# Norms of the keys from a split square: one fp32 pass becomes two fp32r passes, with a subtraction on VectorE

## The chip, the cores and the metric

The kernel runs on one core of a Trainium2 chip. The time is that of the device, in microseconds (us), the median of three runs. The inputs are fixed, so every run does the same work.

## The reference, cut to what matters

The program is two stages on a stream of shape 16 x 256 x 128 (batch, tokens, channels), float32. The first stage is one attention layer with a bias by position. The second stage, where the change is, has six layers, each of local attention with 16 heads of 64 and a gated feed-forward part:

```python
def attn_layer(x, Wqkv, qs, ksc, Wo):
    qkv = x @ Wqkv
    q, k, v = split into 16 heads of 64
    q = l2norm(q) * qs                  # l2norm(t) = t / max(norm(t), 1e-12)
    k = l2norm(k) * ksc
    q = q * cos * scale + rotate_half(q) * sin * scale
    k = k * cos / scale + rotate_half(k) * sin / scale
    out = local_attention(q, k, v)      # windows of 32, softmax over 64 keys
    return out @ Wo

for i in range(6):
    x = attn_layer(shift_tokens(x), ...) + x
    x = ffn_layer(shift_tokens(x), ...) + x   # layer norm, W1, GELU gate, W2
```

What the change touches is `norm(k)`: the sum over 64 channels of the squared keys, before the scale and the rotation.

## The kernel before, in words

Channels lie on the partitions, tokens along the free dimension. Two heads of 64 channels fill the 128 partitions, so a batch element (a "sequence") has eight steps, p = 0 to 7, and one layer has 16 sequences. The second stage is one long software pipeline of steps, written out by hand for each engine in a function `step`; each engine runs its instructions in the order of the code and waits on semaphores. Loops carry it over the layers.

In a step, TensorE first makes the queries and keys of two heads (L558 to L560: 128 x 512 in the PSUM bank QK, six fp32r passes, as weights and input are each split in a high part and a rest). Then come the scores of the pair two steps back (L571, L574), the transposes of the probabilities of an older pair (L584), at some p the values (L616 to L618), the output projection (L627) and the feed-forward matmuls (L594 to L600, L694 to L696, L659), the product of probabilities and values (L643, L646), and at the end of the step the norms: L678 sums the squared keys with the matrix of ones `blk` (fp32, 128 x 256), L680 the squared queries, two columns for each block of 128 tokens. Both write the bank NV. The next step's L558 stands behind them in TensorE's queue, and it overwrites QK.

VectorE multiplies QK by the cosines (L851) and shuffles it (L852), takes a reciprocal (L901), makes the unit keys from the norms of the step before (L912, L914; after the masked scores in some steps), makes masked scores and their maxima (L929, four times), and evacuates values (L877) and head outputs (L890). At the start of the next step it waits for a strip of scaled probabilities from GpSimd (L826), and at some p does feed-forward work (L939, L832, L833, L843) ahead of L851. ScalarE takes logarithm and exponential of the norms (L1048, L1054), copies the transposed probabilities (L1070), squares QK (L1075), and does the four exponentials (L1125). GpSimd multiplies by the sines (L1201), scales the probabilities of another pair (L1180, L1185), adds the rotated halves (L1212) and at p = 4, 6 and 7 does more (L1218, the shift L1169 and L1171, L1222).

In every second ("odd") sequence ScalarE loads the GELU table at p = 3 and the other one after it, and does the exponentials of that step only in p = 4. The code of VectorE and GpSimd then puts the reciprocal and the scaling late in p = 4 (`late`).

Names in rows: QY is the pair of banks QK and YY, TN the pair TT and NV, xs stands for xs2. The squares before:

```python
act.wait_ge(qkx_ready, G + 1 + FIRST)
act.wait_ge(n_done, G + FIRST)
a(sq[:, :], QK[:, :], ACT.Square).then_inc(sq_ready, 1)
```

Of the kernel before, what the change touches and what calls it, by code (L numbers as in the profile page):

```python
# [17 lines left out]
F32R = mybir.dt.float32r  # L18
ALU = mybir.AluOpType
ACT = mybir.ActivationFunctionType  # L20
AX = mybir.AxisListType.X

P = 128
B, T, D = 16, 256, 128
# [52 lines left out]
def sequence_kernel(nc, x, consts, toeplitz, hope_w, hope_v, attn_w, ffn_w, out):  # L77
    with ExitStack() as ctx:
        def sb(name, shape, dt=F32):
            return ctx.enter_context(nc.sbuf_tensor(name, shape, dt))  # L80

        def sem(name):
            return ctx.enter_context(nc.semaphore(name))
# [9 lines left out]
        causalb = sb("causalb", [P, S0W], BF16)  # L93
        mean_w = sb("mean_w", [P, P])
        eps = sb("eps", [P, 1])

        dev = sb("dev", [P, T])
        dsq = sb("dsq", [P, T])
# [32 lines left out]
        xr = sb("xr", [P, 2, T], F32R)  # L131
        cosw = sb("cosw", [P, 2 * T])
        sinw = sb("sinw", [P, 2 * T])
        sq = sb("sq", [P, 2 * T])
        qkc = sb("qkc", [P, 2, 2 * T])
        qkx = sb("qkx", [P, 2, 2 * T])
        qks = sb("qks", [P, 2, 2 * T])
# [31 lines left out]
        QK, YY = QY[:, 0, :], QY[:, 1, :]  # L169
        TT, NV = TN[:, 0, :], TN[:, 1, :]  # L170

        ident = cst[:, C_ID:C_ID + P]
        blk = cst[:, C_BLK:C_BLK + P]
# [46 lines left out]
        ptp_ready = sem("ptp_ready")  # L220
        rec_ready = sem("rec_ready")
        aot_ready = sem("aot_ready")
        xm_ready = sem("xm_ready")
        xs2_ready = sem("xs2_ready")
        fxn_ready = sem("fxn_ready")
        w1g_ready = sem("w1g_ready")
# [11 lines left out]
        vhigh_ready = sem("vhigh_ready")  # L238
        xh_ready = sem("xh_ready")
        sq_ready = sem("sq_ready")  # L240
        log2_ready = sem("log2_ready")
        rn_ready = sem("rn_ready")
        p_ready = sem("p_ready")
# [148 lines left out]
        def _(pe):  # L392
# [153 lines left out]
            def step(l, n, at, p, k0, k1, k2, k3, role, odd):  # L546
                G = n * NCH + p
                if k0:
                    w, qk = p * WCH, QK
                    if role == "first":  # L550
                        pe.wait_ge(low_ready, l * NCH + p + 1 + FIRST)
                    if p == 0:
                        pe.wait_ge(xr_ready, 2 * n + 2 + FIRST)
                    pe.wait_ge(sq_ready, G + FIRST)
                    for i in range(2):
                        c = w + i * P
                        o = qk[:, i * T:(i + 1) * T]
                        mm(o, wr[:, c:c + P], xh[:, odd, :], start=True, stop=False)  # L558
                        mm(o, wh[:, c:c + P], xr[:, odd, :], start=False, stop=False)  # L559
                        last = mm(o, wh[:, c:c + P], xh[:, odd, :], start=False, stop=True)  # L560
                    last.then_inc(qk_done, 1)
# [108 lines left out]
                                  wf[:, F_B:F_B + 1], start=True, stop=True)  # L670
                    last.then_inc(b1_done, 1)
                if k0:
                    pe.wait_ge(sq_ready, G + 1 + FIRST)
                    pe.wait_ge(kr_ready, G + FIRST)
                    pe.wait_ge(rq_ready, G + FIRST)
                    if role == "second" and p == 7:
                        pe.wait_ge(b1_ready, l + 1 + FIRST)
                    mm(NV[:, 0:T], blk, sq[:, T:2 * T], start=True, stop=True)  # L678
                    for t in range(TQ):
                        last = mm(NV[:, T + 2 * t:T + 2 * t + 2], sq[:, t * P:(t + 1) * P], cst[:, C_BLK:C_BLK + P:HD],  # L680
                                  start=True, stop=True)
                    last.then_inc(n_done, 1)
# [20 lines left out]
        def _(dve):  # L703
            v = nc.vector
            for own in (setup_ready, casts_ready, hbias_ready, ln_ready, k0_ready, v0_ready,
                        max0_ready, pt0_ready, rec0_ready, aot0_ready, x1_ready, tables_ready, clear_ready, v_ready,
                        qkc_ready, qkx_ready, kr_ready, rq_ready, max_ready, ptp_ready, rec_ready, aot_ready,
                        xm_ready, xs2_ready, fxn_ready, w1g_ready, b1_ready, fval_ready, xnew_ready, total_ready):
                dve.sem_inc(own, FIRST)

            def scale(dst, e):
# [9 lines left out]
            v.tensor_copy(identb[:, :], ident).then_inc(casts_ready, 1)  # L721
            v.tensor_copy(causalb[:, :], cst[:, C_CAUSAL:C_CAUSAL + S0W]).then_inc(casts_ready, 1)
            v.tensor_copy(identr[:, :], ident).then_inc(casts_ready, 1)
            dve.wait_ge(hope_in, 32)

            v.tensor_scalar(hbias[:, 0:4], hv[:, V_BQ:V_BQ + 4], HD0 ** -0.5, cst[:, C_ONE:C_ONE + 1],
# [83 lines left out]
            def step(l, n, at, p, k0, k1, k2, k3, role, odd):  # L810
# [46 lines left out]
                masked(G, p, k0, k1)  # L857
                if late:
                    unit(G, p, k0, k1)
                if role == "second" and p == 7:  # L860
                    dve.wait_ge(b1_done, l + 1 + FIRST)
                    v.tensor_tensor(b1g[:, :], NV[:, B1_AT:B1_AT + 2 * FC], wf[:, F_B1:F_B1 + 2 * FC], ALU.add)\
                        .then_inc(b1_ready, 1)
# [94 lines left out]
        def _(act):  # L958
            a = nc.scalar.activation
            for own in (dsq_ready, log_ready, rstd_ready, q0_ready, p0_ready, high_ready, vhigh_ready,  # L960
                        xh_ready, sq_ready, log2_ready, rn_ready, p_ready, pt_ready, fdsq_ready,
                        flog_ready, frstd_ready, nh_ready, w1h_ready, fgate_ready, fact_ready):
                act.sem_inc(own, FIRST)
            nc.scalar.preload_act_table_set("natural_log_exp_and_others")
# [77 lines left out]
            def step(l, n, at, p, k0, k1, k2, k3, role, odd):  # L1042
# [29 lines left out]
                if k0:  # L1072
                    act.wait_ge(qkx_ready, G + 1 + FIRST)
                    act.wait_ge(n_done, G + FIRST)
                    a(sq[:, :], QK[:, :], ACT.Square).then_inc(sq_ready, 1)  # L1075
                if k2 and p in (1, 2):
                    gate(n - 2, p, odd, k3)
                if turn:
# [317 lines left out]
```

## Time and profile before

| what | value |
|---|---|
| median of 3 runs | 4743.21 us (4741.79 to 4745.37) |
| the profiled execution | 4731.31 us, span 4729.5 us |
| TensorE matmul busy | 4506.5 us, 95%, 33712 instructions |
| TensorE weight loads | 3517.7 us, 74% |
| VectorE busy | 3590.9 us, 76% |
| ScalarE busy | 3450.1 us, 73% |
| GpSimd busy | 3706.0 us, 78% |
| mean granted clock of TensorE | 0.984 |

The span is the time between the first and the last instruction in the trace; the execution's own time holds a little more around it. A busy share is an average over steps that differ, so it does not say which engine another one waited for. That is read from the chain of work and from the timeline of single steps. Matmuls overlap in the records: of two matmul rows in a row, the distance of the starts is the time that one occupies the engine, and the duration of a row is longer than that. A group written "x2" or "x4" in the timeline merges neighbouring instructions; an fp32 matmul stands as two instructions.

### The profile page before, as it was taken

How to read it: one execution, taken by the hardware profiler on the slowest of the kernel's cores; microseconds unless marked ns; L12 is line 12 of the kernel's file. 1: busy time of each engine (PE TensorE's matmuls, PEld its weight loads, DVE VectorE, ACT ScalarE, POOL GpSimd, SP SyncE). 2: the span in 40 equal slices, each digit the busy share in tenths (PEclk: the TensorE clock that was granted, in tenths of full speed). 3: DMA queues.
4: the chain of work that ended last, by engine and by line, in shares of the span. 5: the costliest groups of instructions: out<-in, count | busy, mean ns of one | idle time of the engine just before them, and what ended most of it. 6: DMA issues, size and time to landing. Idle time of an engine off the chain costs nothing.

```text
span 4729.5 us, 120507 instructions
## 1 busy us (share of the span) xinstructions
PE 4506.5 (95%) x33712; PEld 3517.7 (74%) x33712; DVE 3590.9 (76%) x14136; ACT 3450.1 (73%) x11475; POOL 3706.0 (78%) x5602
## 2 busy tenths in 40 slices
PE   8999799999999999999999999999999999999997
PEld 5666577777777777777777777777777777777775
DVE  5666478778778787778787777787777877788876
ACT  4555477777777777777777777778777777777775
POOL 4444488888878888878888888888888888888885
PEclk9999799999999999999999999999999999999999
DMA  1000000000000000000000000000000000000000
GB/s 72 0 0 0 2 13 2 2 2 2 9 17 2 2 2 2 10 17 2 2 2 2 9 17 2 2 2 2 9 17 2 2 2 2 11 2 2 2 2 19
DMA packets 8896, 31.39 MB, mean 7 GB/s; under 512 B 704, under 2 KB 5568, under 8 KB 7232
## 3 DMA queue, kind: packets, MB, share of 16 engines
q1 hardware_dynamic: 8256, 23.92, 1.4%
q8 instruction: 272, 4.46, 0.4%
q14 instruction: 368, 3.01, 0.2%
HBM read 21.82 MB, written 2.10 MB: 5 GB/s over the span
## 4 chain that ended last, share of the span: by engine, by line
PE 50%; POOL 24%; issue 14%; DVE 7%; ACT 4%; DVEq 1%; POOLq 0%; DMA 0%; ACTq 0%; SPq 0%
POOL pp L1185 8%; POOL qkr L1212 7%; PE TN L584 5%; PE TN L678 4%; PE QY L627 4%; DVE qkx L852 4%; PE OO L643 4%; POOL qks L1201 3%; PE SS L571 3%; PE QY L558 3%; PE FF L659 3%; PE TN L680 3%; PE OO L522 2%; PE TN L505 2%; PE QY L559 2%
## 5 line engine op out<-in xcount | busy, mean ns | idle before, releaser
L1125 ACT ACTIVATE pp<-pp,nb 128x128 f32<-128x128 f32 (+1 forms) x3072 | 1235.6, 404 | 454.2 <-DVE nb L929 454.2
L1201 POOL TENSOR_TENSOR qks<-qkx,sinw 128x512 f32<-128x512 f32 x768 | 980.7, 1277 | 646.0 <-DVE qkx L852 632.5
L1212 POOL TENSOR_TENSOR qkr<-qkc,qks 128x512 f32<-128x512 f32 x768 | 982.5, 1279 | 3.9
L929 DVE CUSTOM_DVE_ANT_0 pp<-SS,cst,rq 128x128 f32<-128x128 f32 (+1 forms) x3072 | 938.7, 361 | 19.3 <-PE TN L584 10.2
L1185 POOL TENSOR_SCALAR pp<-pp,rec 128x160 f32<-128x160 f32 (+1 forms) x2304 | 861.6, 392 | 0.0
L1070 ACT ACTIVATE pt<-TN 128x512 f32<-128x512 f32 x768 | 457.4, 596 | 361.3 <-PE TN L584 356.6
L851 DVE TENSOR_TENSOR qkc<-QY,cosw 128x512 f32<-128x512 f32 x768 | 528.6, 688 | 165.6 <-PE QY L560 148.5
L826 DVE STREAM_TRANSPOSE pt<-pp 32x64 f32<-32x64 f32 x768 | 182.8, 238 | 571.3 <-POOL pp L1185 567.6
L1125 ACT ACTIVATION_READ_ACCUMULATOR pp<-pp,nb 128x1 f32 x3072 | 577.6, 188 | 0.0
L852 DVE STREAM_SHUFFLE qkx<-QY 128x512 f32<-128x512 f32 x768 | 563.8, 734 | 0.0
L1075 ACT ACTIVATE sq<-QY 128x512 f32<-128x512 f32 x768 | 456.0, 594 | 137.7 <-DVE qkx L852 137.4
L584 PE MATMUL TN<-cst,pp 128*128 128x128 f32 x3072 | 511.4, 290 | 32.7 <-POOL pp L1185 32.3
L558 PE MATMUL QY<-xh,wr 128*128 128x256 f32 x1536 | 501.6, 327 | 28.4 <-issue 19.2
L678 PE MATMUL TN<-sq,cst 128*128 128x256 f32 x1536 | 521.7, 421 | 4.8 <-ACT sq L1075 4.1
L680 PEld LDWEIGHTS TN<-cst,sq 128*128 128x128 f32 x3072 | 468.0, 193 | 40.8
L643 PE MATMUL OO<-pt,vs 128*64 128x160 f32 x3072 | 381.1, 327 | 87.2 <-ACT pt L1070 80.2
L584 PEld LDWEIGHTS TN<-cst,pp 128*128 128x128 f32 x3072 | 328.4, 144 | 172.9 <-issue 141.3
L559 PE MATMUL QY<-xr,wh 128*128 128x256 f32 x1536 | 436.0, 284 | 0.0
L560 PE MATMUL QY<-xh,wh 128*128 128x256 f32 x1536 | 435.7, 284 | 0.0
L643 PEld LDWEIGHTS OO<-pt,vs 128*64 128x64 f32 x3072 | 153.1, 136 | 374.9 <-ACT pt L1070 247.3
L627 PE MATMUL QY<-aot,wf 128*128 128x256 f32 x1536 | 398.1, 382 | 0.5 <-DVE aot L890 0.5
L680 PE MATMUL TN<-cst,sq 128*128 128x2 f32 x3072 | 389.2, 231 | 0.0
(154 smaller groups left out, 10751.8 us busy)
## 6 DMA issues: line engine op xcount, KB each, us to landing
wa<-in_attn_w SPq DMA_DIRECT2D x6, 1538.0 KB, 7.2
wf<-in_ffn_w SPq DMA_DIRECT2D x6, 512.0 KB, 3.7
wf<-in_ffn_w SPq DMA_DIRECT2D x6, 388.0 KB, 4.4
stream<-in_x SPq DMA_DIRECT2D x4, 512.0 KB, 12.3
out_y<-skip SPq DMA_DIRECT2D x4, 512.0 KB, 3.6
toep<-in_toeplitz SPq DMA_DIRECT2D x1, 1536.0 KB, 10.8
cst<-in_consts SPq DMA_DIRECT2D x1, 1296.5 KB, 7.5
wf<-in_ffn_w SPq DMA_DIRECT2D x6, 192.5 KB, 2.5
```

What stands on the lines that cost most here:

```text
L558: mm(o, wr[:, c:c + P], xh[:, odd, :], start=True, stop=False)
L584: last = nc.tensor.transpose(TT[:, k * P:(k + 1) * P], pp[:, p % 2, i, at_key:at_key + P], ident)
L627: last = mm(YY[:, 0:T], wf[:, F_O + c * P:F_O + (c + 1) * P], aot[:, 1 - odd, c, :], start=(c == 0), stop=(c == NCH - 1))
L643: mm(OO[i * HD:(i + 1) * HD, 0:KB], vs[:, 0, c, i, :], pt[:, par, i, 0, :], start=True, stop=False, skip_group_check=True)
L678: mm(NV[:, 0:T], blk, sq[:, T:2 * T], start=True, stop=True)
L680: last = mm(NV[:, T + 2 * t:T + 2 * t + 2], sq[:, t * P:(t + 1) * P], cst[:, C_BLK:C_BLK + P:HD], start=True, stop=True)
L852: v.stream_shuffle(qkx[:, p % 2, :], qk[:, :], SWAP).then_inc(qkx_ready, 1)
L929: last = v.tensor_tensor_reduce(pp[:, par, i, lo:hi], SS[:, i, lo:hi], cst[:, C_LOCAL + lo:C_LOCAL + hi], rq[:, par, k:k + 1], BIG, ALU.ad ...
L1125: last = a(pp[:, par, i, lo:hi], pp[:, par, i, lo:hi], ACT.Exp, bias=nb[:, par, k:k + 1], scale=-1.0, accum_out=psum[:, par, k:k + 1])
L1185: last = g.tensor_scalar(pp[:, par, i, lo:hi], pp[:, par, i, lo:hi], rec[:, par, k:k + 1], 1.0, ALU.mult, ALU.mult)
L1201: g.tensor_tensor(qks[:, p % 2, :], qkx[:, p % 2, :], sinw[:, :], ALU.mult).then_inc(qks_ready, 1)
L1212: g.tensor_tensor(qkr[:, par, :], qkc[:, par, :], qks[:, par, :], ALU.add).then_inc(qkr_ready, 1)
```

## The change

ScalarE no longer squares queries and keys in one instruction. It writes the squared keys rounded to fp32r into `sqh`, the squared queries in fp32 into `sq`, and squares the keys in place in PSUM. VectorE subtracts `sqh` from these exact squares and writes the rest, again as fp32r, into `sqr`. TensorE sums `sqh` and `sqr` in two fp32r passes with `blkr`, an fp32r copy of the matrix of ones, in place of one fp32 matmul. TensorE now waits for `sqr_ready` before the norms, and before it overwrites QK.

```diff
+        blkr = sb("blkr", [P, P], F32R)
-        sq = sb("sq", [P, 2 * T])
+        sq = sb("sq", [P, T])
+        sqh = sb("sqh", [P, T], F32R)
+        sqr = sb("sqr", [P, T], F32R)
...
# TensorE, start of a step and its end
-                    pe.wait_ge(sq_ready, G + FIRST)
+                    pe.wait_ge(sqr_ready, G + FIRST)
...
-                    pe.wait_ge(sq_ready, G + 1 + FIRST)
+                    pe.wait_ge(sqr_ready, G + 1 + FIRST)
                     pe.wait_ge(kr_ready, G + FIRST)
                     pe.wait_ge(rq_ready, G + FIRST)
...
-                    mm(NV[:, 0:T], blk, sq[:, T:2 * T], start=True, stop=True)
+                    mm(NV[:, 0:T], blkr[:, :], sqh[:, :], start=True, stop=False)
+                    mm(NV[:, 0:T], blkr[:, :], sqr[:, :], start=False, stop=True)
...
# VectorE, once at the start; then in each step, after the masked scores
+            v.tensor_copy(blkr[:, :], blk)
...
+                if k0:
+                    dve.wait_ge(sq_ready, G + 1 + FIRST)
+                    v.tensor_tensor(sqr[:, :], QK[:, T:2 * T], sqh[:, :], ALU.subtract).then_inc(sqr_ready, 1)
...
# ScalarE
-                    a(sq[:, :], QK[:, :], ACT.Square).then_inc(sq_ready, 1)
+                    a(sqh[:, :], QK[:, T:2 * T], ACT.Square).then_inc(sqh_ready, 1)
+                    a(sq[:, :], QK[:, 0:T], ACT.Square)
+                    act.wait_ge(sqh_ready, G + 1 + FIRST)
+                    a(QK[:, T:2 * T], QK[:, T:2 * T], ACT.Square).then_inc(sq_ready, 1)
```

VectorE's queue in a step p = 1 or 2, from the second half of the masked scores (the instructions written ISA) on, before:

```order
L929 ISA pp,nb<-SS,cst,rq 128x128
L929 ISA nb 128x1
L929 ISA pp,nb<-SS,cst,rq 128x160
L929 ISA nb 128x1
L890 COPY aot<-OO 128x256
L826 STREAM_TRANSPOSE pt<-pp 32x2x32
```

and now, where the same lines have the numbers L939, L900 and L833:

```order
L939 ISA pp,nb<-SS,cst,rq 128x128
L939 ISA nb 128x1
L939 ISA pp,nb<-SS,cst,rq 128x160
L939 ISA nb 128x1
L869 TENSOR_TENSOR sqr<-QY,sqh 128x256
L900 COPY aot<-OO 128x256
L833 STREAM_TRANSPOSE pt<-pp 32x2x32
```

Between the last masked score and the copy of the head outputs stands the subtraction.

ScalarE's queue from the copy of the transposed probabilities to the exponentials, before:

```order
L1070 ACTIVATE pt<-TN 128x4x128
L1073 REGISTER_ALU
L1075 ACTIVATE sq<-QY 128x512
L1125 ACTIVATE pp,psum<-pp,nb 128x128
L1125 ACTIVATE pp,psum<-pp,nb 128x160
L1125 ACTIVATE pp,psum<-pp,nb 128x128
```

and now, the exponentials being L1138:

```order
L1080 ACTIVATE pt<-TN 128x4x128
L1083 REGISTER_ALU
L1085 ACTIVATE sqh<-QY 128x256
L1086 ACTIVATE sq<-QY 128x256
L1088 ACTIVATE QY<-QY 128x256
L1138 ACTIVATE pp,psum<-pp,nb 128x128
L1138 ACTIVATE pp,psum<-pp,nb 128x160
L1138 ACTIVATE pp,psum<-pp,nb 128x128
```

One Square of 512 columns has become three of 256, ahead of the same exponentials.

TensorE's queue at the end of a step, where TN<-sq is the sum of the squares, before:

```order
L627 MATMUL QY<-aot,wf 128x256 x2
L643 MATMUL OO<-pt,vs 64x160 x2
L646 MATMUL OO<-pt,vs 64x128 x2
L673 REGISTER_ALU
L678 MATMUL TN<-sq,cst 128x256
L680 MATMUL TN<-cst,sq 128x2 x2
```

and now:

```order
L648 MATMUL OO<-pt,vs 64x160 x2
L651 MATMUL OO<-pt,vs 64x128 x2
L678 REGISTER_ALU
L683 MATMUL TN<-sqh,blkr 128x256
L684 MATMUL TN<-sqr,blkr 128x256
L686 MATMUL TN<-cst,sq 128x2 x2
```

One fp32 matmul has become two fp32r passes at the same place; nothing else has moved.

## Rows read from the trace of the kernel before

**Rows 1.** The page: busy time by engine, and the chain that ended last.
```profile
PE 4506.5 (95%) x33712; PEld 3517.7 (74%) x33712; DVE 3590.9 (76%) x14136; ACT 3450.1 (73%) x11475; POOL 3706.0 (78%) x5602
PE 50%; POOL 24%; issue 14%; DVE 7%; ACT 4%; DVEq 1%; POOLq 0%; DMA 0%; ACTq 0%; SPq 0%
```

**Rows 2.** Groups of the source line L851, the whole span: count, ns, first and last start.
```profile
L851 DVE TENSOR_TENSOR qkc<-QY,cosw x768: 678/691/693, 538.9 to 4674.9; 128x512 f32<-128x512 f32 x192
```

**Rows 3.** Timeline, VectorE, L851: start us, us, line, operands, [idle before].
```profile
2529.58 0.69 DVE L851 TENSOR_TENSOR qkc<-QY,cosw 128x512 f32<-128x512 f32 x1
2535.04 0.68 DVE L851 TENSOR_TENSOR qkc<-QY,cosw 128x512 f32<-128x512 f32 x1
2539.88 0.68 DVE L851 TENSOR_TENSOR qkc<-QY,cosw 128x512 f32<-128x512 f32 x1
2544.76 0.69 DVE L851 TENSOR_TENSOR qkc<-QY,cosw 128x512 f32<-128x512 f32 x1
2550.03 0.69 DVE L851 TENSOR_TENSOR qkc<-QY,cosw 128x512 f32<-128x512 f32 x1 [0.83 <-PE QY L560]
2555.37 0.69 DVE L851 TENSOR_TENSOR qkc<-QY,cosw 128x512 f32<-128x512 f32 x1
2561.07 0.69 DVE L851 TENSOR_TENSOR qkc<-QY,cosw 128x512 f32<-128x512 f32 x1
2565.54 0.69 DVE L851 TENSOR_TENSOR qkc<-QY,cosw 128x512 f32<-128x512 f32 x1
2571.15 0.69 DVE L851 TENSOR_TENSOR qkc<-QY,cosw 128x512 f32<-128x512 f32 x1
```

**Rows 4.** Timeline, all engines, inside the step p = 4.
```profile
2549.03 0.36 PE L558 MATMUL QY<-xh,wr 128*128 128x256 f32 x1
2551.81 0.59 ACT L1075 ACTIVATE sq<-QY 128x512 f32<-128x512 f32 x1
2552.88 0.69 DVE L877 COPY vs<-FF 128x512 f32<-128x512 f32 x1
2553.40 0.70 PE L678 MATMUL TN<-sq,cst 128*128 128x256 f32 x2
2553.94 0.50 PE L680 MATMUL TN<-cst,sq 128*128 128x2 f32 x4
2554.22 0.24 DVE L826 STREAM_TRANSPOSE pt<-pp 32x64 f32<-32x64 f32 x1 [0.27 <-POOL pp L1185]
2554.30 0.36 PE L558 MATMUL QY<-xh,wr 128*128 128x256 f32 x1
```

**Rows 5.** Timeline, VectorE to TensorE, at the end of p = 0.
```profile
2534.64 0.48 DVE L939 TENSOR_SCALAR fval<-FF,b1g 128x256 f32<-128x256 f32 x1 [0.53 <-ACT fgate L1134]
2535.17 0.38 PE L694 MATMUL FF<-nh,w1r 128*128 128x256 f32 x1
2535.39 0.28 PE L695 MATMUL FF<-nr,w1h 128*128 128x256 f32 x1
2535.51 0.28 PE L696 MATMUL FF<-nh,w1h 128*128 128x256 f32 x1
```

**Rows 6.** Groups by line and shape, whole span: count, busy us, mean ns.
```profile
L870 DVE TENSOR_TENSOR stream<-QY,stream 128x256 f32<-128x256 f32 x96 | 40.1, 418 | 0.0
L1090 ACT ACTIVATE dsq<-FF 128x256 f32<-128x256 f32 x96 | 34.8, 362 | 5.6 <-PE FF L659 5.6
```

**Rows 7.** Timeline, ScalarE, two reads of PSUM in a row.
```profile
2524.08 0.37 ACT L1048 ACTIVATE lg<-TN 128x260 f32<-128x260 f32 x1
2524.35 0.46 ACT L1051 ACTIVATE logv<-FF,eps 128x256 f32<-128x256 f32 x1
```

**Rows 8.** Timeline, VectorE, the strip at the end of p = 7.
```profile
2570.88 0.24 DVE L826 STREAM_TRANSPOSE pt<-pp 32x64 f32<-32x64 f32 x1 [1.15 <-POOL pp L1185]
```

**Rows 9.** Timeline, VectorE, L851 at both ends of a GELU sequence's p = 4.
```profile
2507.11 0.69 DVE L851 TENSOR_TENSOR qkc<-QY,cosw 128x512 f32<-128x512 f32 x1 [0.85 <-PE QY L560]
2514.05 0.69 DVE L851 TENSOR_TENSOR qkc<-QY,cosw 128x512 f32<-128x512 f32 x1
```

More of the change, by code:

```diff
@@ L222, in sequence_kernel @@
         aot_ready = sem("aot_ready")
+        sqr_ready = sem("sqr_ready")
         xm_ready = sem("xm_ready")
@@ L240, in sequence_kernel @@
         sq_ready = sem("sq_ready")
+        sqh_ready = sem("sqh_ready")
         log2_ready = sem("log2_ready")
@@ L707, in _ @@
                         qkc_ready, qkx_ready, kr_ready, rq_ready, max_ready, ptp_ready, rec_ready, aot_ready,
-                        xm_ready, xs2_ready, fxn_ready, w1g_ready, b1_ready, fval_ready, xnew_ready, total_ready):
+                        sqr_ready, xm_ready, xs2_ready, fxn_ready, w1g_ready, b1_ready, fval_ready, xnew_ready, total_ready):
                 dve.sem_inc(own, FIRST)
@@ L960, in _ @@
             for own in (dsq_ready, log_ready, rstd_ready, q0_ready, p0_ready, high_ready, vhigh_ready,
-                        xh_ready, sq_ready, log2_ready, rn_ready, p_ready, pt_ready, fdsq_ready,
+                        xh_ready, sqh_ready, sq_ready, log2_ready, rn_ready, p_ready, pt_ready, fdsq_ready,
                         flog_ready, frstd_ready, nh_ready, w1h_ready, fgate_ready, fact_ready):
```

## The prediction, made before the changed kernel was run

> **What bounds the kernel now.** I read the page first: busy times, then the chain that ended last [rows 1]. TensorE is busy 95% and holds half of the chain, but GpSimd holds a quarter and "issue" a seventh, so TensorE is the leader in some steps only. The second stage is one step repeated 768 times, one pair of heads each; the multiplication by the cosines (L851) runs once per step and is my ruler [rows 2]. The timeline of one sequence (eight steps, p = 0 to 7, not a GELU one) gives these lengths from cosine start to cosine start [rows 3]: 5.46, 4.84, 4.88, 5.27, 5.34, 5.70, 4.47, 5.61, together 41.57 us. The reader should see that they differ, and ask of each what set it.
>
> Inside p = 4 [rows 4]: cosines at 2550.03; the last masked read-out starts at 2552.88 and the next VectorE instruction with it, so VectorE is free at +2.85; Square starts at +1.78 and ends at +2.37; the norm matmuls start at +3.37, the small ones at +3.91, the next Q/K matmuls at +4.27. From the first Q/K matmul of a step (2549.03) to its cosines is 1.00. TensorE arrives at the norms a full 1.0 us after the squares are ready. So here the squares have slack, and TensorE leads: 5.27 from Q/K to Q/K.
>
> **The change part by part.**
>
> *TensorE, removed and added.* The fp32 norm matmul occupies 2553.40 to 2553.94 = 0.54 after a short stop [rows 4]. fp32r passes of 256 columns after a stop are seen at L694: the second starts 0.22 after the first, the third 0.12 after the second [rows 5], and I take 0.22 and 0.12 for the two new ones. Pair: 0.34 instead of 0.54. Saving 0.20 per step; in a stream without stop the same 0.2. It is 154 us over 768 steps if TensorE led everywhere. Bounds: nothing (should a pass cost what half of the fp32 one costs, 0.27 each), and 0.30.
>
> *ScalarE.* One Square of 512 columns (0.59) becomes three of 256. A 256-column read of PSUM takes 0.362 [rows 6], and two such operations follow each other by 0.27 (2524.08 to 2524.35) [rows 7]. Three: 2 x 0.27 + 0.36 = 0.90, so the last lands 0.31 later: +2.68 in p = 4. The third waits for the first, which ended 0.18 earlier; that costs nothing. Behind the squares in ScalarE's queue stand the exponentials, which wait for the masked scores (+2.85), so in plain steps the 0.31 is hidden there too, with some 0.17 to spare. If that cover were gone, each step would bear up to 0.31.
>
> *VectorE.* The new subtraction stands behind the four masked operations. That is the core of the case. It stands there in every one of the 768 steps. Its squares are there at +2.68, so it starts at +2.85, takes 0.42 like the 128x256 sum of PSUM and SBUF at L870 [rows 6], and ends at +3.27. VectorE to TensorE costs 0.05 (2534.64 + 0.48 = 2535.12, matmul at 2535.17) [rows 5]. Norms at +3.32, then 0.34 for the pair, 0.36 for the small matmuls (2553.94 to 2554.30), 1.00 to the next cosines [rows 4]:
>
> 3.32 + 0.34 + 0.36 + 1.00 = 5.02 us.
>
> This is a new closed loop, VectorE to TensorE to VectorE, and no step can be shorter. Before, the norms needed only Square (+2.37) and the unit vectors, and the loop was well under the shortest step. Behind the subtraction wait the copies of the values and of the head outputs; they have until +4.19, when the transposed strip comes from GpSimd (2554.22 - 2550.03). By the durations of rows they need 2.85 + 0.42 + 0.69 + 0.42 = 4.38 in steps with a value copy, 0.19 too much; but VectorE starts an instruction before the row of the one ahead has ended, so I take 0 and keep 0.19 at p = 4 as the bound. Bounds of the loop: 4.92 (the subtraction's result through in 0.37, no time for the signal) and 5.25 (squares 0.4 later than worked out, so 0.23 beyond the masked block).
>
> *By position, in the plain sequence:*
> p0, 5.46: VectorE waits for the gate, which ScalarE reads after its exponentials (the 0.53 idle at L939) [rows 5]; unchanged, 0.
> p1, 4.84 to 5.02: +0.18.
> p2, 4.88: loop 5.02, but TensorE itself needs 5.27 - 0.20 = 5.07 with its full load: +0.19.
> p3, 5.27 to 5.07: -0.20.
> p4, 5.34: the strip at +4.19 and the two halves of xs2 behind it lead; 0.
> p5, 5.70: TensorE leads (W2): -0.20.
> p6, 4.47 to 5.02: +0.55.
> p7, 5.61: GpSimd leads. It is busy without a gap from p6's shuffle through the shift to the strip at 2570.88, 9.81 after p6's cosines (2561.07) [rows 3, 8]. With 0.27 more, p6 and p7 take 10.08 whatever p6 does, so p7 gives back 0.54 (to 5.06).
> Sum: 0.18 + 0.19 - 0.20 - 0.20 + 0.55 - 0.54 = -0.02.
>
> *In the odd (GELU) sequences* p3 has its squares late, as the table load stands ahead of them, and the loop waits for ScalarE: it eats the 0.20 that TensorE would save, 0 instead of -0.20; p5 there is led by ScalarE's exponentials, 0 instead of -0.20. p4 is 6.94 long (2507.11 to 2514.05) [rows 9]: Square, two sets of exponentials, the reciprocal of the sums, GpSimd's scaling, the strip, the cosines, one straight chain. ScalarE's 0.31 and 0.05 for a dispatch more go onto it: +0.36. Sum: -0.02 + 0.20 + 0.20 + 0.36 = +0.74.
>
> With 48 sequences of each kind: 48 x (0.74 - 0.02) = +35 us. The one copy at the start (128x128) counts 0. The profiled execution took 4731.3 (span 4729.5 and 1.8 around it); it becomes 4766. The median shown is 4743.2, 12 above the profiled one, so I forecast 4778, 0.7% slower.
>
> A rule to weigh. The busy row says TensorE 95%, GpSimd 78% [rows 1]. The Trainium skill (Perfetto Trace Analysis, Identifying the Most-Contended Engine) advises to find the engine with the highest occupancy and work on that first, though for TensorE it distrusts matmul busy time and would look at weight loads, here 3517.7 us or 74%. By the first half of it this change is a gain of 154 us (rival A, whose chance and time are worked out from rows below); by the second half TensorE is not the leader and the gain is doubtful. The trace sides with the second half at p1, p2, p6 and p7.
>
> **The rivals.**
> A. TensorE leads nearly everywhere and its 0.20 counts in full: 4743 - 154 = 4589. For it: 95% busy. Against it: p1, p2, p6 and p7 wait for others already. 4%.
> B. The saving counts at p3 and p5, and the subtraction's loop comes out at 4.8 or less, since VectorE overlaps more than I read; then p1, p2 and p6 stay as they are: 48 x (-0.4) + 48 x 0.36 = -2, and with p3 and p5 of the odd ones too, 48 x (-0.8) + 17 = -21 us, 4722. Faster from a loop under 4.85 on. Against it: 2.85 + 0.42 alone are 3.27. 12%.
> C. No change that can be measured (within 9 us): the p4 chain absorbs its 0.36 and p1 and p2 their 0.18 in waits I did not see. 4743. 14%.
> D. ScalarE, not the masked block, ends last before the subtraction: squares in place in PSUM cost 0.2 more than 0.36. The loop is 5.2, p1, p2, p3, p6 grow by a further 0.18 each and odd p4 by 0.2: 96 x 0.72 + 10 = 79 more, 4857. For it: only 0.17 of slack. 18%.
> E. The change does not do what it says: a pass over the exact ones matrix costs as much as half an fp32 matmul. Then the loop is 5.22 and the savings are gone: 4743 + 35 + 96 x 0.9 = 4864. Against it: L694 to L696 at 0.12. 4%.
> My forecast, the loop at 5.02: 48%.
>
> **How the numbers follow.** The likeliest, 4778; its own range 4750 to 4815 (the loop 4.92 to 5.1 in five of eight steps, 0.08 x 480 = 38 us upwards; downwards less, since p2 and p3 stay with TensorE). The range for 8 in 10 takes in the rest of B and most of D: 4718 to 4855. What a measurement of this kernel can tell from no change is about 0.2%, 9.5 us. Slower: forecast 46, D 18, E 4, together 68%. Same: C 14 and 3 from the edges of the others, 17%. Faster: A 4, B 11, 15%.
>
> **What would show it.** In the changed trace: the two passes 0.12 apart; Squares ending near +2.7; the subtraction starting right where the last masked operation ends, +2.85; TensorE with a stop before the norms that ends with the subtraction, in p1, p2 and p6; p6 near 5.02 and p7 near 5.06; odd p4 near 7.30; p3 of plain sequences near 5.07. TensorE's busy share falls, VectorE's rises by 768 x 0.42 = 323 us. I am wrong if p6 stays below 4.8 (B), or if the subtraction starts after +2.95 because it waits for ScalarE (D), or if p3 does not shrink (E).

## The result, and the profile after

The changed kernel took 4774.6 us (median of 4 runs, 4770.6 to 4778.8), the kernel before 4742.5 on the same chip (4737.5 to 4745.4): a ratio of 1.0067, with a 95% interval of 1.0051 to 1.0083. It is slower by 0.7%. The forecast was 4778, ratio 1.0073 to the median shown then.

The page of the profiled execution (span 4768.8 us, 39.3 more than before). First row: busy time by engine; second: the chain that ended last.

```profile
PE 4373.2 (92%) x33712; PEld 3403.1 (71%) x33712; DVE 3851.7 (81%) x14905; ACT 3692.3 (77%) x13011; POOL 3708.2 (78%) x5602
POOL 39%; issue 24%; DVE 16%; PE 15%; ACT 5%; DVEq 1%; POOLq 0%; DMA 0%; ACTq 0%; SPq 0%
```

Against [rows 1] TensorE lost 133 us of work and 3 points of its share, and the kernel became longer. VectorE's busy time rose by 261 us and not by the 323 forecast, as the rows of the subtraction (322.5 us in all) overlap their neighbours'. TensorE's part of the chain fell from 50% to 15%, VectorE's rose from 7% to 16%, GpSimd's from 24% to 39%. This row alone shows no loop: the kernel without the subtraction (below), which is faster than before, has nearly the same one.

```profile
POOL 38%; issue 22%; PE 16%; DVE 15%; ACT 7%; DVEq 1%; POOLq 0%; DMA 0%; ACTq 0%; SPq 0%
```

The groups by line and shape of the changed kernel (count, busy us, mean ns, then the idle time before it and what ended that):

```profile
L869 DVE TENSOR_TENSOR sqr<-QY,sqh 128x256 fp32r<-128x256 f32 x768 | 322.5, 420 | 12.1 <-ACT QY L1088 6.9
L1085 ACT ACTIVATE sqh<-QY 128x256 fp32r<-128x256 f32 x768 | 290.8, 379 | 78.3 <-DVE qkx L859 78.3
L1086 ACT ACTIVATE sq<-QY 128x256 f32<-128x256 f32 x768 | 300.1, 391 | 0.0
L1088 ACT ACTIVATE QY<-QY 128x256 f32<-128x256 f32 x768 | 311.0, 405 | 0.0
L683 PE MATMUL TN<-sqh,blkr 128*128 128x256 f32 x768 | 292.8, 381 | 218.0 <-DVE sqr L869 207.8 <-DVE b1g L872 1.9
L684 PE MATMUL TN<-sqr,blkr 128*128 128x256 f32 x768 | 216.3, 282 | 0.0
```

The last columns point to the cause. VectorE waited for the last square (L1088) for only 6.9 us in 768 steps, while TensorE waited for the subtraction (L869) for 207.8 us ahead of the norms. The subtraction is late because it stands behind the masked scores, and TensorE, where it waits at the norms, waits for the subtraction. That these waits set the time is shown by the runs below.

The cosines of one plain sequence of the changed kernel, the ruler of [rows 3] (timeline of VectorE; start, duration):

```profile
1424.76 0.69 DVE L858 TENSOR_TENSOR qkc<-QY,cosw 128x512 f32<-128x512 f32 x1
1430.22 0.68 DVE L858 TENSOR_TENSOR qkc<-QY,cosw 128x512 f32<-128x512 f32 x1
1435.24 0.69 DVE L858 TENSOR_TENSOR qkc<-QY,cosw 128x512 f32<-128x512 f32 x1
1440.33 0.69 DVE L858 TENSOR_TENSOR qkc<-QY,cosw 128x512 f32<-128x512 f32 x1
1445.41 0.69 DVE L858 TENSOR_TENSOR qkc<-QY,cosw 128x512 f32<-128x512 f32 x1 [0.61 <-PE QY L565]
1450.79 0.69 DVE L858 TENSOR_TENSOR qkc<-QY,cosw 128x512 f32<-128x512 f32 x1
1456.27 0.68 DVE L858 TENSOR_TENSOR qkc<-QY,cosw 128x512 f32<-128x512 f32 x1
1461.28 0.69 DVE L858 TENSOR_TENSOR qkc<-QY,cosw 128x512 f32<-128x512 f32 x1 [0.60 <-PE QY L565]
1466.33 0.69 DVE L858 TENSOR_TENSOR qkc<-QY,cosw 128x512 f32<-128x512 f32 x1
```

The lengths are 5.46, 5.02, 5.09, 5.08, 5.38, 5.48, 5.01, 5.05. The steps of 4.8 and 4.5 us are gone, and five of the eight now lie between 5.01 and 5.09. Inside p = 1, which begins at 1430.22 (timeline, all engines):

```profile
1432.17 0.41 ACT L1088 ACTIVATE QY<-QY 128x256 f32<-128x256 f32 x1
1432.76 0.38 DVE L939 CUSTOM_DVE_ANT_0 pp<-SS,cst,rq 128x160 f32<-128x160 f32 x1
1433.07 0.09 DVE L939 DVE_READ_ACCUMULATOR2_ANT nb<- 128x1 f32 x1
1433.07 0.42 DVE L869 TENSOR_TENSOR sqr<-QY,sqh 128x256 fp32r<-128x256 f32 x1
1433.55 0.39 PE L683 MATMUL TN<-sqh,blkr 128*128 128x256 f32 x1 [0.30 <-DVE sqr L869]
1433.77 0.28 PE L684 MATMUL TN<-sqr,blkr 128*128 128x256 f32 x1
1433.89 0.50 PE L686 MATMUL TN<-cst,sq 128*128 128x2 f32 x4
1434.25 0.36 PE L563 MATMUL QY<-xh,wr 128*128 128x256 f32 x1
```

The squares end at +2.36. The subtraction starts at +2.85, with the last masked read-out, and ends at +3.27. The pair starts at +3.33, the small matmuls 0.34 after it, the next Q/K 0.36 after those, the cosines 0.99 later: 5.02.

In p = 2, which begins at 1435.24, TensorE does not wait:

```profile
1438.10 0.42 DVE L869 TENSOR_TENSOR sqr<-QY,sqh 128x256 fp32r<-128x256 f32 x1
1438.63 0.39 PE L683 MATMUL TN<-sqh,blkr 128*128 128x256 f32 x1
```

The subtraction ends at +3.28, the pair starts at +3.39, without idle time before it, 0.06 later than in p = 1. So in p2, as in p3, TensorE's own work leads (5.09 and 5.08, forecast 5.07) and the loop stands just behind it.

Averaged over the 36 plain and 36 GELU sequences of the layers' middles, in us:

| p | plain before | plain after | change | forecast | GELU before | GELU after | change | forecast |
|---|---|---|---|---|---|---|---|---|
| 0 | 5.46 | 5.49 | +0.03 | 0 | 5.63 | 5.56 | -0.07 | 0 |
| 1 | 4.85 | 5.02 | +0.17 | +0.18 | 4.90 | 5.02 | +0.12 | +0.18 |
| 2 | 4.88 | 5.09 | +0.21 | +0.19 | 4.93 | 5.08 | +0.15 | +0.19 |
| 3 | 5.27 | 5.08 | -0.19 | -0.20 | 5.25 | 5.23 | -0.02 | 0 |
| 4 | 5.35 | 5.39 | +0.04 | 0 | 6.94 | 7.28 | +0.34 | +0.36 |
| 5 | 5.69 | 5.48 | -0.21 | -0.20 | 5.48 | 5.48 | 0 | 0 |
| 6 | 4.47 | 5.02 | +0.55 | +0.55 | 4.44 | 5.03 | +0.59 | +0.55 |
| 7 | 5.57 | 5.12 | -0.45 | -0.54 | 5.63 | 5.13 | -0.50 | -0.54 |

The 39.3 us divide so: 36 plain sequences +4.4, 36 GELU sequences +22.1, the sequences at the layers' starts and ends +6.4 (together 32.9 from the first to the last cosines), the time up to the first cosines +4.0, the end +2.3 (rounded). Of the 4.0 most looks like scatter of the start: the first cosines came between 538.9 and 542.9 in the profiles of all kernels here, whatever they changed, and in a second profile of the changed kernel at 540.3. That second profile also shows how far single sums scatter: in it the 36 plain sequences are 3.0 us longer than before, the GELU ones 26.6, and from the first to the last cosines it is 40.5 us instead of 32.9.

### The profile page after: what moved, and what is told of

Read it like the earlier page. It is cut to its first block, busy times and chain, and to the rows that moved or that the text cites. A ratio compares the mean times of both kernels' runs of the same rounds, so it can differ in the third digit from the quotient of the medians.

```text
span 4768.8 us, 122814 instructions
## 1 busy us (share of the span) xinstructions
PE 4373.2 (92%) x33712; PEld 3403.1 (71%) x33712; DVE 3851.7 (81%) x14905; ACT 3692.3 (77%) x13011; POOL 3708.2 (78%) x5602
## 4 chain that ended last, share of the span: by engine, by line
POOL 39%; issue 24%; DVE 16%; PE 15%; ACT 5%; DVEq 1%; POOLq 0%; DMA 0%; ACTq 0%; SPq 0%
POOL qkr L1225 15%; POOL pp L1198 14%; DVE qkx L859 8%; POOL qks L1214 5%; ACT pp L1138 4%; DVE pp L939 3%; POOL pp L1193 2%; PE TN L510 2%; PE OO L527 2%; PE FF L415 2%; DVE qkc L858 1%; PE SS L499 1%; PE QY L499 1%; POOL xr L1182 1%; POOL xr L1184 1%
## 5 line engine op out<-in xcount | busy, mean ns | idle before, releaser
L1138 ACT ACTIVATE pp<-pp,nb 128x128 f32<-128x128 f32 (+1 forms) x3072 | 1236.1, 405 | 197.3 <-DVE nb L939 195.7
L939 DVE CUSTOM_DVE_ANT_0 pp<-SS,cst,rq 128x128 f32<-128x128 f32 (+1 forms) x3072 | 939.5, 362 | 22.8 <-PE TN L589 14.6
L1138 ACT ACTIVATION_READ_ACCUMULATOR pp<-pp,nb 128x1 f32 x3072 | 577.8, 188 | 0.0
L683 PE MATMUL TN<-sqh,blkr 128*128 128x256 f32 x768 | 292.8, 381 | 218.0 <-DVE sqr L869 207.8
L833 DVE STREAM_TRANSPOSE pt<-pp 32x64 f32<-32x64 f32 x768 | 182.7, 238 | 304.6 <-POOL pp L1198 286.1
L686 PEld LDWEIGHTS TN<-cst,sq 128*128 128x128 f32 x3072 | 409.9, 191 | 0.0
L683 PEld LDWEIGHTS TN<-sqh,blkr 128*128 128x128 f32 x768 | 144.0, 187 | 366.2 <-DVE sqr L869 360.4
L686 PE MATMUL TN<-cst,sq 128*128 128x2 f32 x3072 | 387.7, 231 | 0.0
```

The source lines that it names most:

```text
L939: last = v.tensor_tensor_reduce(pp[:, par, i, lo:hi], SS[:, i, lo:hi], cst[:, C_LOCAL + lo:C_LOCAL + hi], rq[:, par, k:k + 1], BIG, ALU.ad ...
L1138: last = a(pp[:, par, i, lo:hi], pp[:, par, i, lo:hi], ACT.Exp, bias=nb[:, par, k:k + 1], scale=-1.0, accum_out=psum[:, par, k:k + 1])
```

## The experiments

All times are ratios to the kernel before on the same chip (its medians were 4733.0, 4731.7, 4732.2 and 4738.8 in the four groups of runs), with 95% intervals.

The theory, L: the new loop (masked scores, subtraction, pair, Q/K, cosines) sets p1, p2 and p6 (in p2 TensorE's own work stands just beyond it, as shown above), and the GELU chain bears ScalarE's longer squares. The rivals: the squares themselves are late (D); the passes are dearer than read (E).

### The pair alone, without the subtraction

```
-  dve.wait_ge(sq_ready, ...); v.tensor_tensor(sqr, QK[keys], sqh, subtract).then_inc(sqr_ready, 1)
+  (sqr set to zero once; TensorE waits for sq_ready)
```

> The changed kernel without VectorE's subtraction: the second fp32r pass reads a tile of zeros, so the norms of the keys lack the rest of the squares (that part of the computation is left out), and TensorE waits for the three squares alone. Theory L (the loop VectorE - TensorE - VectorE sets the steps p = 1, 2, 6): with the loop gone p1 goes back to about 4.85, p6 to 4.47 (p7 then again near 5.6), while TensorE's 0.20 us stays saved at p3 and p5 of the plain sequences and at p3 of the GELU ones; the GELU p4 keeps ScalarE's +0.31. Per plain sequence -0.4 us against the kernel before, per GELU one +0.1, and some 6 us less at the layer starts: about 4720 us, faster than before by 0.4 to 0.5%. Theory S (ScalarE's longer squares are what costs): it stays slower than before, 4760 to 4780. Theory T (TensorE's capacity is the bound and only the subtraction hides it): 4743 - 154 = 4590.

Measured: 0.9976 (0.9966 to 0.9987). The cosines at both ends of its p3 and at the end of p4 in a plain sequence (first three lines), and around p3 and p4 of the GELU sequence after it (last three):

```profile
1430.84 0.68 DVE L858 TENSOR_TENSOR qkc<-QY,cosw 128x512 f32<-128x512 f32 x1
1435.54 0.69 DVE L858 TENSOR_TENSOR qkc<-QY,cosw 128x512 f32<-128x512 f32 x1 [0.28 <-PE QY L565]
1440.89 0.69 DVE L858 TENSOR_TENSOR qkc<-QY,cosw 128x512 f32<-128x512 f32 x1
1471.61 0.68 DVE L858 TENSOR_TENSOR qkc<-QY,cosw 128x512 f32<-128x512 f32 x1
1476.61 0.69 DVE L858 TENSOR_TENSOR qkc<-QY,cosw 128x512 f32<-128x512 f32 x1 [0.59 <-PE QY L565]
1484.27 0.69 DVE L858 TENSOR_TENSOR qkc<-QY,cosw 128x512 f32<-128x512 f32 x1
```

With all the squares and the cheap passes but no subtraction, p1, p2 and p6 have their old lengths (means 4.85, 4.86, 4.48), so neither D nor E makes the 5.02: the subtraction does. Plain sequences gained 28.7 us in 36, 0.80 each and twice the 0.4 expected, since p3 is 4.70 and not 5.07. TensorE's first Q/K matmuls, for the cosines at the start of p2 (1425.98), p3 and p4, show why:

```profile
1424.38 0.36 PE L563 MATMUL QY<-xh,wr 128*128 128x256 f32 x1
1429.46 0.36 PE L563 MATMUL QY<-xh,wr 128*128 128x256 f32 x1
1434.54 0.36 PE L563 MATMUL QY<-xh,wr 128*128 128x256 f32 x1
```

They are 5.08 apart, while the cosines come 1.60, 1.38 and 1.00 after them: VectorE starts p2 and p3 late and catches up. So what TensorE saves in p1, p2 and p3 is kept until it shows at p3 (the three steps are 0.59 shorter together, and 0.57 of it is p3's); with p5's 0.2 this makes the 0.80. The prediction, which let the saving count in p3 and p5 alone, had this term at half its size.

The gain of the whole, 12.8 us, is still little more than half of the 0.4 to 0.5% expected. GELU sequences lost 10.7 us in 36 where 3.6 were expected, and start, layer edges and end together lost 5 us where a gain was expected. In GELU sequences p3 is 5.00 in the rows instead of 5.25, and p4 then 7.66 instead of 6.94. What TensorE saves in p3 is waited for again in p4, as the two are one chain on ScalarE: together 12.64 on average, before 12.20.

### The squares alone

```
-  a(sq, QK, Square)
+  a(sqh, QK[keys], Square); a(sq[queries], QK[queries], Square); a(sq[keys], QK[keys], Square)
```

> The kernel before with ScalarE's part of the change alone: three squares of 256 columns in place of one of 512 (the rounded one is written and not used, the other two give the same tile as before), one fp32 norm matmul, no subtraction. Theory L: only the GELU p4, where the squares stand in one chain with two sets of exponentials, grows, by 0.31 us: 48 x 0.31 = 15 us, 4757; p1, p2, p6 unchanged at 4.84, 4.88, 4.47. Theory S: this alone gives the whole loss, 4770 to 4780. Theory T: no change, 4743.

Measured: 1.0045 (1.0031 to 1.0058). Plain sequences are unchanged (1495.7 us in 36, before 1495.8), although p6 went from 4.47 to 4.66: p7 gave it back (5.57 to 5.38). That is what the prediction's reading, GpSimd holding the two together, would give. In the middles of the layers all the loss is in GELU sequences (12.8 us in 36), where p4 is 7.33 long; the rest of the profile's 26 us is at the layers' edges (8), the start and the end (5).

### The squares alone, but not in the GELU chain

The same, with one Square of 512 columns left at p = 3 and 4 of the GELU sequences.

> The kernel before with three squares of 256 columns in place of one of 512 in all steps but the two, p3 and p4 of the GELU sequences, that lie in one chain of ScalarE with the two table loads and the GELU. Theory G (the 0.39 us that p3 and p4 together lost in the run with the squares alone is the whole loss of ScalarE's part): p3 + p4 are back at 12.2 us, ratio to the kernel before 1.000. Rival (the squares cost wherever ScalarE does them, through the exponentials behind them): the ratio stays near 1.0045 less a twelfth.

Measured: 1.0012 (1.0003 to 1.0021). The cosines at the start of p3, p4 and p5 in a GELU sequence, of the kernel with three squares everywhere:

```profile
1480.46 0.69 DVE L852 TENSOR_TENSOR qkc<-QY,cosw 128x512 f32<-128x512 f32 x1
1485.73 0.69 DVE L852 TENSOR_TENSOR qkc<-QY,cosw 128x512 f32<-128x512 f32 x1 [0.84 <-PE QY L561]
1493.06 0.69 DVE L852 TENSOR_TENSOR qkc<-QY,cosw 128x512 f32<-128x512 f32 x1
```

and of the kernel that spares the two steps:

```profile
1474.32 0.69 DVE L852 TENSOR_TENSOR qkc<-QY,cosw 128x512 f32<-128x512 f32 x1
1479.59 0.69 DVE L852 TENSOR_TENSOR qkc<-QY,cosw 128x512 f32<-128x512 f32 x1 [0.84 <-PE QY L561]
1486.54 0.69 DVE L852 TENSOR_TENSOR qkc<-QY,cosw 128x512 f32<-128x512 f32 x1
```

7.33 against 6.95. ScalarE's two further operations cost 0.38 in this one place. Elsewhere they are not quite free, as was expected, but cost 0.12% of the time: 0.8 us in the 72 sequences of the layers' middles, the rest at the layers' edges, the start and the end.

### The subtraction with the old matmul

```
-  mm(NV[keys], blkr, sqh, start=True, stop=False); mm(NV[keys], blkr, sqr, start=False, stop=True)
+  mm(NV[keys], blk, sqh as fp32, start=True, stop=True)
```

> The changed kernel with TensorE's part undone: one fp32 pass over the rounded squares with the fp32 matrix of ones, behind the same wait for the subtraction (whose result is then not summed: the rest of the squares is left out). Theory L: the loop is 3.32 + 0.54 + 0.36 + 1.00 = 5.22, and TensorE-led steps are back at 5.27. Against the kernel before: p1 +0.37, p2 +0.39, p6 +0.75, p7 -0.35, p3 and p5 0, GELU p4 +0.34 and p3 +0.2: 1.2 us per plain and 1.6 per GELU sequence, 48 x 2.8 = 134 us, 4875. So TensorE's saving inside the changed kernel is worth about 100 us, though it is worth only some 20 to 25 without the subtraction. Theory S: 4775 plus the 0.20 only where TensorE leads (p3, p5), about 4795. Theory T: 4775 + 154 = 4929.

Measured: 1.0234 (1.0220 to 1.0248). The steps p1, p2, p3, p6 are 5.21, 5.28, 5.27, 5.22 long, 0.19 to 0.20 over those of the changed kernel. So the pair does save its 0.20, in the loop too; p3 is back at its length of before. The whole is less than the 134 us (2.8%) expected; the middles came as expected (96 us in 72 sequences, expected 101), the layers' edges did not. The shares of the change depend on the order in which it is taken apart. After the squares (+0.45%): the subtraction a further +1.9% (1.0234 - 1.0045), then the cheap passes -1.7% (1.0067 - 1.0234); or the cheap passes first, -0.7% (0.9976 - 1.0045), then the subtraction +0.9% (1.0067 - 0.9976).

### The queries' norms first

```
-  wait_ge(sqr_ready, ...); the pair; the four small matmuls
+  wait_ge(sq_ready, ...); the four small matmuls; wait_ge(sqr_ready, ...); the pair
```

> The changed kernel with the small matmuls of the queries' norms ahead of the two passes for the keys, behind the wait for the squares alone; the wait for the subtraction stands just before the two passes. The result is complete. Theory L: the 0.36 us of the small matmuls leaves the loop, which becomes 3.32 + 0.34 + 1.0 = 4.7 us. p1 goes back to about 4.85 (the gate value leads it again), p6 to 4.7 with p7 5.35 in exchange, GELU p3 from 5.23 to 5.07, p2 stays with TensorE at 5.07: 96 x 0.17 + 48 x 0.16 = 24 us less than the changed kernel, 4750. Theory S: no change against the changed kernel, 4775, as ScalarE does the same. Theory T: the same, 4775.

Measured: 1.0021 (1.0012 to 1.0030), 0.46% below the changed kernel. Timeline around the norms, in a step p = 1:

```profile
1428.23 0.61 PE L684 MATMUL TN<-cst,sq 128*128 128x2 f32 x4
1428.53 0.42 DVE L869 TENSOR_TENSOR sqr<-QY,sqh 128x256 fp32r<-128x256 f32 x1
1429.00 0.39 PE L687 MATMUL TN<-sqh,blkr 128*128 128x256 f32 x1 [0.16 <-DVE sqr L869]
1429.22 0.28 PE L688 MATMUL TN<-sqr,blkr 128*128 128x256 f32 x1
1429.34 0.28 PE L563 MATMUL QY<-xh,wr 128*128 128x256 f32 x1
```

The small matmuls (L684) run while TensorE would wait for the subtraction, so from the pair to Q/K it is 0.34 instead of 0.70. The loop is then short enough: p1 and p2 are 4.85, p3 5.03. No instruction of VectorE or ScalarE changed, so this shows that the loop was closed through TensorE's 0.70. In the layers' middles all the gain is in plain sequences, 20 us in 36. p2 was expected to stay at 5.07 and did not, for the same reason as without the subtraction. GELU sequences gained nothing (1577.3 us in 36, changed kernel 1577.5): p4 is 7.60 instead of 7.28, and p6 and p7 are longer in some of them (last section).

### The subtraction doubled

```
+  v.tensor_tensor(sqd, QK[keys], sqh, subtract)      # a second one, its result unused
```

> The changed kernel with the subtraction done twice (first into a tile that nothing reads). Theory L: every step that the loop sets grows by the distance of two subtractions, 0.33 us, to about 5.35: p1 (5.02), p2 (5.09), p3 (5.08), p6 (5.01), p7 (5.05) of plain sequences, together +1.5 us, and about +1.3 in GELU ones; p0, p4, p5 stay at 5.47, 5.4, 5.48. 48 x 2.8 = 134 us more than the changed kernel, ratio to the kernel before about 1.035. Rival V (VectorE's capacity, 0.42 us of 81% busy, and no loop): the idle time of VectorE takes it in, and only the GELU p4 grows: 48 x 0.33 = 16 us, ratio about 1.010.

Measured: 1.0460 (1.0444 to 1.0476). The subtractions and the pair, in a step p = 5 whose cosines start at 1446.01:

```profile
1448.85 0.43 DVE L870 TENSOR_TENSOR sqd<-QY,sqh 128x256 fp32r<-128x256 f32 x1
1449.19 0.42 DVE L871 TENSOR_TENSOR sqr<-QY,sqh 128x256 fp32r<-128x256 f32 x1
1449.66 0.39 PE L684 MATMUL TN<-sqh,blkr 128*128 128x256 f32 x1 [0.73 <-DVE sqr L871]
```

The second starts 0.34 after the first, and p1, p2 and p3 are 5.35 long, 0.33 over 5.02 (0.27 over their own 5.09 and 5.08 in p2 and p3, where TensorE had led): every step of the loop pays for VectorE's time in full. The total is more than expected (1.035), because p4 grew as well (5.72, GELU 7.60), and p7: there VectorE's queue itself was too long, and the copies and the strip behind the subtraction came late (the strip at +4.56 in p4, without idle time before it, instead of +4.19). The prediction's "0.19 too much at p4" was that danger; one subtraction costs 0.04 of it, two 0.37.

### VectorE makes the split

```
-  three Squares on ScalarE; v.tensor_tensor(sqr, QK[keys], sqh, subtract)
+  one Square of 512 columns; v.tensor_copy(sqh, sq[keys]); v.tensor_tensor(sqr, sq[keys], sqh, subtract)
+  (queries' norms first)
```

> A version that should beat both: ScalarE squares as before the change (one instruction of 512 columns, so the GELU chain does not grow), VectorE makes the rounded copy of the keys' squares and the rest from SBUF after the masked scores, and in the GELU p4 only at the end of its queue; TensorE sums the queries' squares first. The result is complete. Theory L: the copy adds 0.2 to the subtraction, so the loop is 3.32 + 0.2 + 0.34 + 1.0 = 4.9 us: p1 4.9, p2 4.9, p3 5.07, p5 5.5, p6 4.9 with p7 5.15 in exchange, p4 5.35 to 5.5 as the value and head copies come later; GELU p4 back near 6.95 plus what p3 gives (p3 + p4 = 12.2). Per plain sequence -0.3 us, per GELU one 0.0, layer starts -6 us: 4743 - 20 = 4723, ratio 0.996. It fails (ratio 1.00 or above) if p4 takes the full 0.53 of the two VectorE instructions, or if two SBUF operands slow GpSimd.

Measured: 1.0247 (1.0233 to 1.0261), far off. In a step p = 1 that begins at 1449.11:

```profile
1451.95 0.37 DVE L908 CAST sqh<-sq 128x256 fp32r<-128x256 f32 x1
1452.36 0.47 DVE L910 TENSOR_TENSOR sqr<-sq,sqh 128x256 fp32r<-128x256 f32 x1
1452.88 0.39 PE L687 MATMUL TN<-sqh,blkr 128*128 128x256 f32 x1 [0.21 <-DVE sqr L910]
```

The copy takes nearly as long as a subtraction (mean 0.406) and not the half of it, the subtraction behind it 0.485, and the pair starts at +3.77 instead of +3.33. What the order of the norms saves is used up, the loop is 5.06 again, and VectorE's queue (87% busy) pushes p4 to 5.85 and p7 to 5.81. It does keep the GELU chain shorter (p4 7.11).

### The GELU chain as before, in the changed kernel

```
+  if GELU sequence and p in (3, 4): two Squares of 256 columns, the fp32 matmul, no subtraction
```

> The changed kernel with p3 and p4 of the GELU sequences as before the change (two squares of 256 columns into SBUF in exact fp32, one fp32 norm matmul, no subtraction). Theory G (in these sequences the change costs through ScalarE's chain, which runs over p3 and p4): p3 + p4 go from 12.51 back to about 12.25 us, the other steps stay where the changed kernel has them, so 47 x 0.26 = 12 us less, ratio to the kernel before 1.004. Rival (the GELU steps only pass on what the loop costs elsewhere): ratio unchanged at 1.0067.

Measured: 1.0077 (1.0063 to 1.0090), not below the changed kernel's 1.0067, although p3 and p4 were 5.27 and 6.98 in its profile as they should be. The two kernels had been timed on different chips, so both went to one chip:

> The changed kernel itself, to stand on the same chip as the one with the two steps of the GELU chain undone, since the two were timed on different chips so far (4774.6 us beside a kernel before of 4742.5; 4763.9 beside 4732.2). Expected: ratio to before 1.0067, as measured, on this chip some 4765 us if the kernel before takes 4733.

> The changed kernel with p3 and p4 of the GELU sequences as before the change, once more, beside the changed kernel on one chip. Theory T (the 0.26 us per sequence that p3 and p4 give back reach the end): 12.51 down to 12.25 in 48 sequences is 12 us, so it is 0.25% faster than the changed kernel, ratio to before 1.004. Rival U (the next steps give it back: in the profile p6 and p7 of the same sequences were 0.17 longer together, and stretches at the lower granted clock had 134 us rather than 105): within 0.1% of the changed kernel or above, ratio 1.006 to 1.008, and the granted clock of its runs is below that of the changed kernel's, as 0.979 to 0.982 in the two profiles.

Measured there: the changed kernel 4768.3 us (4765.8 to 4781.5), ratio 1.0067 (1.0053 to 1.0081); with the chain undone 4761.1 (4759.4 to 4767.1), ratio 1.0050 (1.0036 to 1.0063). The difference of the medians is 7 us. In the profiles the GELU sequences gave back 8.2 us in 36, that is 0.23 each or 11 for 48. So the chain's part seems to reach the end. The two intervals overlap, though, and the steps' lengths are the firmer evidence. The first run's 1.0077 may be scatter (its interval reaches down to 1.0063, and the mean granted clock of single runs of this kernel lay between 0.976 and 0.981, the lower the longer). How much of the 11 us reaches the end stays open.

### Both remedies

The chain as before, and the queries' norms first in all other steps.

> A version that should beat both: the same two GELU steps as before the change, and everywhere else the queries' norms ahead of the keys' two passes, as in the run with the queries first. The result is complete. The plain sequences of that run took 15.6 us less than before in sum (36 of them: 1480.2 against 1495.8), the GELU ones lost 22 us, of which 16 in p3 + p4 and the rest in p6 and p7. With p3 + p4 back at 12.25, and the stretches of low TensorE clock behind the long p4 no more frequent than before, the GELU ones are even: 4733 - 20 = 4713 on the scale of that chip, ratio 0.996. If the ratio comes out at 0.999 or above, the low clock behind p4 is not tied to the longer p4.

Measured: 0.9959 (0.9945 to 0.9972), 4711.4 us beside 4732.2. It beats the changed kernel by 1.1% and the kernel before by 0.4%: p1 to p5 of plain sequences are 4.85, 4.85, 5.03, 5.39, 5.48, GELU sequences are where they were (1555.5 us in 36). So with the two remedies the cheap passes outweigh what the squares and the subtraction cost; a plain sequence gains 0.44 of the 0.80 that it gained without the subtraction.

## Why the prediction was right, and where its terms were off

- The pair: forecast 0.34 instead of 0.54, 0.20 less. Measured 0.34 from L683 to L686, and 0.19 to 0.20 in every step against the run with the old matmul.
- Three squares, forecast to end at +2.68 in p4, 0.31 later: measured mean +2.71. They hold the subtraction for only 6.9 us in all, most of it in p3 of GELU sequences, where the squares were expected to be late; D is out. D was also priced too high: squares 0.2 later than +2.68 end 0.03 behind the masked block, and by the prediction's own sum that makes a loop of 5.05, not 5.2.
- The subtraction from +2.85 to +3.27, the loop 5.02: measured so to the hundredth in p1, and shown to be the cause from both sides (none: 4.85; two: 5.35).
- p2 and p3, forecast 5.07, led by TensorE: measured 5.09 and 5.08, with no wait at the norms. But the step was read too simply. TensorE's period and the distance of the cosines are not the same as long as VectorE lags: without the subtraction p2 is 4.86 and p3 4.70, with the queries' norms first 4.85 and 5.03, and TensorE's period is 5.07 to 5.09 in both. So "p1, p2, p6 and p7 wait for others already", the premise by which p1 and p2 were given no saving, was wrong for p1 and p2, and a plain sequence could have gained 0.80 where rival B priced 0.4. In the changed kernel this does not show, since the loop takes the lag away.
- p6 and p7 held together by GpSimd: in forecast 10.08; measured 10.14, and 10.04 against 10.05 in the run with the squares alone.
- Plain sequences, forecast -0.02: measured +0.12. The mis-sized terms are small ones, p0 and p4 (+0.03, +0.04) and p7, which gave back 0.45 instead of 0.54.
- GELU sequences, forecast +0.74: measured +0.61. The largest miss is p0, counted at nothing and 0.07 shorter; p1 and p2 grew by 0.12 and 0.15, since their means before were 4.90 and 4.93 and not the 4.84 and 4.88 of the plain sequence read. The chain itself was near: p3 and p4 12.20 to 12.51, forecast +0.36. In the second profile of the same kernel the sum of the GELU sequence is +0.74, so a miss of 0.13 is within what two profiles differ by.
- The first and last sequences of the layers were counted as if they were like the others. They are not: the first sequences of five layers went from 229.0 us together to 222.7, the last of six from 264.3 to 268.8. That these add up to near the mean was luck.
- The sum for the second stage, forecast +35: measured +32.9 and +40.5 in the two profiles. That the first lies within 3 us is partly luck, as the two differ by more.

The rule of the most contended engine, weighed ahead of the run: TensorE was 95% busy, and 154 us less work for it were worth 0.24%, some 11 us, in the kernel that has the saving and the squares but no subtraction; with the three squares' own loss of 0.45% taken out, 0.7% or some 33 us, a fifth of the 154. Under the loop, where the pair is itself a part of it, the same passes are worth 1.7%, about half. The Trainium skill (Perfetto Trace Analysis, Identifying the Most-Contended Engine) goes by occupancy for VectorE, ScalarE and GpSimd but calls matmul busy time a bad measure for TensorE and would take useful work against peak and weight loads instead, the latter here 74% against GpSimd's 78%. The trace agrees in so far as 95% busy overstated what less work for TensorE was worth; which steps would pay was told by the step-by-step reading alone.

## What to carry to other kernels

Ask of a new instruction not only how long it is, but behind what it stands in its queue and who waits for it: VectorE was 76% busy, yet 0.42 us more of it closed a loop (VectorE, TensorE, VectorE) that set the step. Where an engine must wait for such a result, put the work that doesn't need it ahead of the wait. Keep additions off the one serial chain of the schedule, which a run with the addition undone in just those steps shows in their lengths; and lay out the odd positions (first and last of a layer) too, as their sign can differ.

## What was not expected of the hardware

- In the kernel in which VectorE makes the split, its fp32 to fp32r copy of 128x256 within SBUF took 0.406 us on average (shortest 0.255, median 0.368, longest 1.396), nearly as long as the subtraction that reads PSUM (0.420), and the subtraction with both operands in SBUF 0.485 (median 0.473, longest 1.435): moving the source out of PSUM did not make the subtraction cheaper. What makes single ones so long is not shown.
- Some time after the long GELU step the granted clock of TensorE can fall. The kernel with both remedies, in three stretches that are roughly the end of p4 with p5, then p6, then p7 of a GELU sequence (length, then busy us and count of PE, PEld, DVE, ACT, POOL, and the clock, DMA share, GB/s):

```profile
1479.40:1486.40 7.00, 6.38 (x51) 4.96 (x49) 4.92 (x20) 4.84 (x20) 6.16 (x10) 1.00 0.01 2
1486.40:1491.80 5.40, 4.31 (x33) 3.09 (x30) 4.60 (x20) 4.75 (x18) 3.90 (x7) 0.92 0.00 0
1491.80:1496.70 4.90, 4.90 (x33) 3.92 (x33) 4.13 (x17) 3.56 (x14) 4.66 (x9) 0.74 0.01 2
```

In the last, and a little in the one before it, the clock was at its lower level, 1.2 GHz, part of the time; ahead of it TensorE had been busy 4.31 of 5.40 us. p6 and p7 took 4.85 and 5.74 there instead of 4.56 and 5.50 in the plain sequence before it, 0.53 for one such stretch. With the queries' norms first, 17 of the 36 GELU sequences have such a stretch in p6 or p7, with both remedies 11, in the changed kernel 3; the mean clock was 0.977 with the queries' norms first and 0.982 in the changed kernel. So a part of what a shorter loop wins goes back this way: with the queries' norms first p6 in GELU sequences was 4.79 on average, against 4.57 in plain ones. The long p4 by itself is not the cause: without the subtraction it is 7.63 long, longer than in any of these, and none of its 36 sequences has the lower clock in p5 to p7. What is stays open.
